# Six fused layers on eight cores: dummy matmuls planned after the real work, new ranks in the order lists, strict alternation of the last experts

## The chip, the cores and the metric

The program runs on all 8 cores of one Trainium2 chip, one launch. Each core takes 8 of the 64 batch items and computes all six layers on them; the cores exchange nothing. The time is that of the slowest core, in microseconds (us).

## What is computed

The reference, cut to its six residual layers (`ln` is a layer norm; shapes are for the whole batch, x is 64 x 64 x 128 and ctx 64 x 128 x 128, all fp32):

```python
x = x + softmax((ln(x) @ Wq.T + bq) @ (ctx @ Wk.T + bk).T / 32) @ ctx     # cross attention
h = ln(x)                                                                  # three gated recurrent layers
for l in range(3):
    c = conv_b[l] + causal_conv4(h, conv_w[l])
    r, i = sigmoid(c @ wr[l].T + br[l]), sigmoid(c @ wi[l].T + bi[l])
    a = sigmoid(log_a[l]) ** (8 * r)
    h = rmsnorm(scan(a, sqrt(clip(1 - a * a, 1e-6)) * (i * c)) @ wo[l].T, norm_w[l])
x = x + rmsnorm(h, norm_out_w)
xn = ln(x)                                                                 # experts choose their tokens
g, idx = top_k(softmax(xn @ gate_w.T).T, 16)                               # 8 experts, 16 of 64 tokens each
x = x + scatter_add(idx, g * (silu(xn[idx] @ w_gate.T) * (xn[idx] @ w_up.T)) @ w_down.T)
q = heads16(ln(x)); k, v = heads16(ctx), heads16(ctx)                      # masked, 16 heads of 8
x = x + softmax(mask(q @ k.T) / sqrt(128)) @ v @ fc
xp, gate = split(ln_affine(x) @ W_in.T + b_in)                             # state space layer, E = 256, N = 16
c = silu(causal_conv4(xp))
u = (c @ W_c.T + b_c) * sigmoid(c @ W_d.T + b_d)
x = x + (x + (ssm_scan(u) * sigmoid(gate)) @ W_out.T + b_out)              # the layer adds x itself too
w = top2_softmax(ln_affine(x) @ router.T + rb)                             # each token: 2 of 8 experts
x = x + sum_e w[e] * (gelu(ln_affine_e(x) @ w1[e] + b1[e]) @ w2[e] + b2[e])
```

## The kernel before

A core's 512 rows (8 items of 64 tokens) are 4 tiles of 128 rows, taken as two halves, 0 and 1, of 2 tiles. `chip.x` (in the trace `c_x`) holds the running x in on-chip memory from the first load to the store. There are three stages: `stage_front` (cross attention and the recurrent layers; its tiles have names that begin with `a_`), `stage_experts0` (the experts that choose tokens; `c_` tiles), and `stage_back` (16-head attention, state space layer, the last 8 experts; `d_` tiles). Weights are loaded once, during the front.

What sets the order. The front and the back are each described as a table of tasks: a name such as ("prob", k), its engine, a length in us, and the tasks that it needs. `plan()` is a list scheduler: at each step it takes, of the tasks that can start soonest, the one with the highest rank (the length of the way to the end, plus a hand-set number from the tables `EARLIER_FRONT` and `EARLIER`, one for each half). Its output is one list. TensorE (PE), ScalarE (ACT), VectorE (DVE) and GpSimd (POOL) each walk this list and issue their own tasks in its order; semaphores do the waiting. So the planned times decide only who goes before whom on an engine. `stage_experts0` has its order written out by hand.

Dummies. `keep_warm` (line 252) is a 128x512 bf16 matmul on an identity that computes nothing wanted; its result goes to a bank that is free then. In the lists it is the task "warm". Before, 300 of them in the front (0.3 us each) and 500 in the back (0.22 us) are tasks of rank -1000, so that `plan()` sets one wherever nothing else can start on PE; those behind the last real task in question are dropped. 140 stay in the front's list and 80 in the back's. By hand there are more: 4 at the end of the front (`SEAM_WARMERS`), 7 (`KEY_WARMERS`) ahead of the transpose of the experts' key at line 873, 2 (`TAIL_WARMERS`) at the end of the first experts.

The experts' seam. After the front's last norm, the affinities are transposed (L547), VectorE picks each expert's 16 tokens in a chain of small operations and makes `c_key`; PE transposes it (L873), gathers rows by matmuls with a selection matrix (L885), and multiplies them by the gate and up weights (L912).

The end of the front. `a_xc` (L791) is the last recurrent output of a half, times the norm weight; PE transposes it back (L540), L796 adds it to x, and a layer norm (L189 to L210, `c_norm`) makes `c_xn`, which PE transposes at L506 for the logits at L511.

The back. For each half and each of its units, `energy` (L1351, L1357) gives scores, DVE takes the maximum (`top`, L1671), ACT makes `d_prob` (L1541) in pieces of four 128x128 blocks, PE transposes them (`probT`, L1366), and `attend` (L1376) and `turn` (L1385) follow. `drive` (L1441) is the state space layer's projection. In the last experts `up` of half u and expert e is 12 matmuls, since fp32 products are split into three rounds: L1489, L1490, L1491. ACT's four Gelu pieces (L1604) make `d_h`; `down` (L1504) is 8 matmuls for the two tiles of the half; DVE adds a tile's answers times its routing weight to x (`answers`, L1780). The 16 ups and downs are numbered i = 8u + e. Banks: down i writes `bank_y[i % 2]`, both tiles side by side, and signals once at its end (semaphore `y_ps`), which DVE waits for. Then x goes out by DMA.

An fp32 matmul runs as two passes, so the trace shows 16 matmul records for the 8 of a down.

## Time and profile before

| | us |
|---|---|
| median of 3 runs | 226.62 (226.2 to 229.36) |
| the profiled execution, its own time | 226.75 |
| span of its slowest core (core 0) | 225.0 |
| around the span (226.75 - 225.0) | 1.75 |
| spans of the 8 cores | 221.5 to 225.0 |

The span runs from a core's first to its last instruction. Busy is the time in which an engine had an instruction under way. PE is TensorE's matmuls, PEld its weight loads; PEclk is the clock granted to TensorE as a share of 2.4 GHz, so that 0.5 is the lower level of 1.2 GHz. A releaser, written `[idle <-engine tile line]` behind a row, is what ended the idle time before it. Dummies count as busy: a high busy share of PE says nothing here of how much wanted work there is.

### The profile page before, as it was taken

The page shows a single profiled execution, that of the slowest core. Times are in us where ns is not written, and L with a number is a line of the kernel's source. Part 1 is how long each engine was busy: PE and PEld are TensorE (multiplying, and loading weights), DVE is VectorE, ACT ScalarE, POOL GpSimd, SP SyncE. Part 2 cuts the span into 40 slices and gives each one's busy share as a digit, 9 for nine tenths or more (in the row PEclk, how much of TensorE's full clock was granted, in tenths as well). Part 3 has the DMA queues.
Part 4 walks back from the last instruction along what each step waited for, and adds up shares of the span by engine and source line. Part 5 has one row for each costly group of instructions (what it writes and reads, how often), then busy time and mean ns, then how long its engine had stood idle before and what let it go on. Part 6 is the DMA issues. An engine that isn't in the chain of part 4 may idle for free.

```text
span 225.0 us, 4217 instructions; the slowest of 8 cores (221.5 to 225.0 us)
## 1 busy us (share of the span) xinstructions
PE 206.4 (92%) x1513; PEld 153.1 (68%) x1513; DVE 135.3 (60%) x428; ACT 125.5 (56%) x350; POOL 34.7 (15%) x78
## 2 busy tenths in 40 slices
PE   5898989898985899988999999999999999999992
PEld 2353534353443899974766677655899999999992
DVE  1358878987657146226748586967893762636312
ACT  3352877969424233334899577850875537554650
POOL 4500000000001991000019620003200010000000
PEclk9999999999999599999999999999999999999999
DMA  6999999920000000000000000000000000000000
GB/s 125 248 318 340 333 333 344 341 90 3 0 0 1 0 4 0 3 0 1 3 0 0 3 0 4 1 3 0 0 3 0 0 4 0 23 3 0 3 1 23
DMA packets 2925, 14.40 MB, mean 64 GB/s; under 512 B 325, under 2 KB 1621, under 8 KB 2136
## 3 DMA queue, kind: packets, MB, share of 16 engines
q1 hardware_dynamic: 2616, 13.74, 19.3%
q10 hardware_dynamic: 288, 0.39, 0.6%
q8 instruction: 12, 0.20, 0.4%
q14 instruction: 9, 0.07, 0.1%
HBM read 13.87 MB, written 0.26 MB: 63 GB/s over the span
## 4 chain that ended last, share of the span: by engine, by line
PE 48%; DVE 3%; ACT 1%; issue 1%; DVEq 0%; ACTq 0%
PE d_bk L1504 13%; PE d_bk L252 7%; PE d_bk L1489 4%; PE d_bk L1441 3%; PE d_bk L1491 3%; PE d_bk L1490 3%; PE d_bk L1366 3%; PE d_bk L1357 3%; PE d_bk L1376 2%; DVE d_xc L1705 1%; PE d_bk L1385 1%; ACT d_h L1604 1%; PE d_bk L1351 1%; PE d_bk L1454 1%; PE d_bk L1419 1%; PE d_bk L1319 1%
## 5 line engine op out<-in xcount | busy, mean ns | idle before, releaser
L252 PE MATMUL a_bk<-c_ident_b 128*128 128x512 bf16 x144 | 38.3, 397 | 2.4 <-POOL c_ident_b L657 2.4
L1604 ACT ACTIVATE d_h<-d_bk,c_w 128x256 f32<-128x256 f32 x64 | 25.1, 476 | 19.9 <-PE d_bk L1491 19.9
L1504 PE MATMUL d_bk<-c_w,d_h 128*128 128x128 f32 x256 | 30.2, 275 | 0.0
L1504 PEld LDWEIGHTS d_bk<-c_w,d_h 128*128 128x128 f32 x256 | 29.6, 192 | 0.1
L252 PEld LDWEIGHTS a_bk<-c_ident_b 128*128 128x128 bf16 x144 | 14.4, 102 | 16.2 <-POOL c_ident_b L657 2.4
L252 PE MATMUL d_bk<-c_ident_b 128*128 128x512 bf16 x80 | 21.9, 380 | 0.6 <-PEq L813 0.6
L1489 PE MATMUL d_bk<-d_fT_hi,c_w_hi 128*128 128x256 f32 x64 | 19.7, 307 | 0.9 <-ACT d_h L1604 0.9
L1541 ACT ACTIVATE d_prob<-d_bk,d_negtop 128x128 f32<-128x128 f32 x64 | 17.8, 379 | 3.6 <-DVE d_negtop L1671 3.6
L1491 PE MATMUL d_bk<-d_fT_hi,d_w_lo 128*128 128x256 f32 x64 | 18.0, 281 | 0.0
L1490 PE MATMUL d_bk<-d_fT_lo,c_w_hi 128*128 128x256 f32 x64 | 17.9, 280 | 0.0
L1780 DVE SCALAR_TENSOR_TENSOR c_x<-d_bk,d_comb,c_x 128x128 f32<-128x128 f32 x32 | 9.7, 346 | 10.5 <-PE d_bk L1504 10.3
L1078 DVE TENSOR_TENSOR c_h<-c_silu,c_u 128x512 f32<-128x512 f32 x8 | 5.5, 688 | 14.8 <-PE c_u L912 14.8
L1671 DVE TENSOR_REDUCE d_negtop<-d_bk 128x4 f32<-128x512 f32 x16 | 10.5, 685 | 5.5 <-PE d_bk L1357 5.4
L1489 PEld LDWEIGHTS d_bk<-d_fT_hi,c_w_hi 128*128 128x128 f32 x64 | 12.1, 189 | 1.9 <-issue 1.8
L252 PEld LDWEIGHTS d_bk<-c_ident_b 128*128 128x128 bf16 x80 | 7.7, 100 | 6.7 <-issue 2.3
L1490 PEld LDWEIGHTS d_bk<-d_fT_lo,c_w_hi 128*128 128x128 f32 x64 | 12.1, 189 | 0.1
L1491 PEld LDWEIGHTS d_bk<-d_fT_hi,d_w_lo 128*128 128x128 f32 x64 | 12.1, 188 | 0.0
L1633 POOL TENSOR_TENSOR d_w_lo<-c_w,c_w_hi 128x512 fp32r<-128x512 f32 x8 | 9.9, 1277 | 13.4 <-DVE c_qd L1667 13.4
L1739 DVE CAST d_fT_hi<-d_fT_e 128x256 fp32r<-128x256 f32 x16 | 4.6, 290 | 10.6 <-ACT d_fT_e L1589 10.5
L912 PE MATMUL c_g<-c_xe,c_gate 128*128 128x128 f32 x64 | 9.4, 295 | 0.6 <-DVE c_xe L1043 0.6
L1366 PE MATMUL d_bk<-c_ident,d_prob 128*128 128x128 f32 x64 | 9.8, 276 | 0.0
L912 PE MATMUL c_u<-c_xe,c_up 128*128 128x128 f32 x64 | 9.3, 293 | 0.0
(296 smaller groups left out, 417.3 us busy)
## 6 DMA issues: line engine op xcount, KB each, us to landing
c_w<-ffn_w SPq DMA_DIRECT2D x2, 2048.0 KB, 19.7
c_gate<-ffn_gate SPq DMA_DIRECT2D x1, 2048.0 KB, 27.8
c_up<-ffn_up SPq DMA_DIRECT2D x1, 2048.0 KB, 33.4
c_down<-ffn_down SPq DMA_DIRECT2D x1, 2048.0 KB, 37.9
c_w<-pack SPq DMA_DIRECT2D x1, 1223.0 KB, 12.0
c_w<-pack SPq DMA_DIRECT2D x1, 594.0 KB, 10.5
c_ctx_n<-ctx SPq DMA_DIRECT2D x1, 512.0 KB, 8.5
c_x<-x SPq DMA_DIRECT2D x2, 128.0 KB, 3.6
```

Source lines behind the costliest of these rows:

```text
L252: nc.tensor.matmul(bank[:].rearrange("p (i k) -> p i k", k=P), eye, eye.unsqueeze(1).broadcast_to([P, 4, P]), start=True, stop=True)
L912: last = nc.tensor.matmul(dst[:, n * COLS:(n + 1) * COLS], w[:, e, n * P:(n + 1) * P], tokens, start=True, stop=True)
L1366: last = nc.tensor.transpose(bank_e[k % 4][:, i * P:(i + 1) * P], prob[:, k % 2, i, :], chip.ident[:])
L1489: nc.tensor.matmul(bank, chip.w1_hi[:, e, inner], fT_hi[:, i % 2, :], start=True, stop=False)
L1490: nc.tensor.matmul(bank, chip.w1_hi[:, e, inner], fT_lo[:, i % 2, :], start=False, stop=False)
L1491: last = nc.tensor.matmul(bank, w1_lo[:, e, inner], fT_hi[:, i % 2, :], start=False, stop=True)
L1504: last = nc.tensor.matmul(bank_y[i % 2][:, t * D:(t + 1) * D], h[:, i % 2, m, t * P:(t + 1) * P], chip.w2[:, e * M + m, :], start=(m == 0) ...
L1541: last = nc.scalar.activation(prob[:, k % 2, i, :], bank_e[k % 4][:, i * KV:(i + 1) * KV], ACT.Exp, bias=negtop[:, k, i:i + 1])
L1604: nc.scalar.activation(h[:, i % 2, m, :], pair(bank_h[m // 2])[:, m % 2, :], ACT.Gelu, bias=chip.weight("b1")[:, e * M + m:e * M + m + 1]) ...
L1633: nc.gpsimd.tensor_tensor(w1_lo[:, k, :], chip.w1[:, k, :], chip.w1_hi[:, k, :].bitcast(F32), ALU.subtract).then_inc(w1_ready, 1)
L1671: nc.vector.tensor_reduce(negtop[:, k, :], bank_e[k % 4][:].rearrange("p (i k) -> p i k", k=KV), AX_X, ALU.max, negate=True).then_inc(negt ...
L1780: last = nc.vector.scalar_tensor_tensor(row, bank_y[i % 2][:, t * D:(t + 1) * D], comb_w[:, u, at:at + 1], row, ALU.mult, ALU.add)
```

## The change

The dummies are planned last. `plan()` now orders the real tasks alone; then `filled()` looks at the gap that the plan leaves on PE before each PE task and puts max(int((gap - 0.11) / 0.22), 0) dummies there, in the front from ("zeros", 0) to ("c_logits", 1), in the back from ("d_stats", 0) to ("down", 0, 1). The front's list now has 143 dummies in place of 140, the back's 45 in place of 80; in the back they stand in 16 places, before in 29. The rank tables of the back are new, as are some lengths (`probT_copy`, `attend`, `turn`, `top`), and a table `LAGS_BACK` sets to 0 the planned hop between certain tasks. `EARLIER_FRONT` stays. A need is added: from i = 5 on, down i-1 comes behind up i, so that PE's order is up 5, down 4, up 6, down 5 and so on. `KEY_WARMERS` goes from 7 to 12, `TAIL_WARMERS` from 2 to 1. And the very last down writes its second tile to another bank (`bank_s`), with a signal of its own for each tile, so that DVE can add the first while PE works on the second.

```diff
-    rank = {name: -1000.0 if name[0] == "warm" else way[name] + earlier(name) for name in tasks}
+    rank = {name: way[name] + earlier(name) for name in tasks}
...
+def filled(tasks, planned, first, last):
+
+    order, end = planned
+    free, filling, out = end[first], False, []
+    for name, start in order:
+        if tasks[name][0] == "PE":
+            if filling:
+                out += [("warm", 0)] * max(int((start - free - WARMER / 2) / WARMER), 0)
+            filling = (filling or name == first) and name != last
+            free = end[name]
+        elif not filling and name == first:
+            filling = True
+        out.append(name)
+    return out
...
-WARMERS_FRONT = 300
+WARMER = 0.22
-KEY_WARMERS = 7
+KEY_WARMERS = 12
...
-TAIL_WARMERS = 2
+TAIL_WARMERS = 1
...
-EARLIER = ({"drive": 40, "prob": 176, "probT": -120, ...
+EARLIER = ({"prob": 3, "down": -29, "best": 38, ...
+LAGS_BACK = {("gelu", "up"): -0.41, ("up", "gelu"): -0.58, ("up", "down"): 0.0, ("down", "up"): 0.0, ("attend", "attend"): 0.0,
...
+    for i in range(5, HALVES * E1):
+        tasks[("down", (i - 1) // E1, (i - 1) % E1)][2].append(("up", i // E1, i % E1))
...
+        answers_of = lambda i, t: (bank_s if t and i == HALVES * E1 - 1 else bank_y[i % 2])[:, t * D:(t + 1) * D]
...
-                    last.then_inc(y_ps, 1)
+                        if t == TPH - 1 or i == HALVES * E1 - 1:
+                            last.then_inc(y_ps, 1)
...
+                        if t and i == HALVES * E1 - 1:
+                            dve.wait_ge(y_ps, i + 2)
```

How the lists move the instructions, at three places. In the changed file line numbers are larger: by 12 in the front's stages, by 14 in most of the back's.

VectorE, end of the front, in the kernel before. `c_stats` to `c_xn` is the norm of half 0; the second `a_xc` and `c_x` rows are half 1's:

```order
L796 TENSOR_TENSOR c_x<-a_bk,c_x 128x256
L189 BN_STATS c_stats<-c_x 128x6 x2
L192 COPY c_spare<-c_stats 128x1
L194 BN_AGGR c_mv<-c_stats 128x2 x2
L210 TENSOR_SCALAR c_xn<-c_x,c_mv,c_rstd 128x128 x2
L791 SCALAR_TENSOR_TENSOR a_xc<-a_bk,c_both_nw,a_sig 128x256
L796 TENSOR_TENSOR c_x<-a_bk,c_x 128x256
```

The same in the changed kernel:

```order
L808 TENSOR_TENSOR c_x<-a_bk,c_x 128x256
L189 BN_STATS c_stats<-c_x 128x6 x2
L192 COPY c_spare<-c_stats 128x1
L194 BN_AGGR c_mv<-c_stats 128x2 x2
L803 SCALAR_TENSOR_TENSOR a_xc<-a_bk,c_both_nw,a_sig 128x256
L210 TENSOR_SCALAR c_xn<-c_x,c_mv,c_rstd 128x128 x2
L808 TENSOR_TENSOR c_x<-a_bk,c_x 128x256
```

Half 1's output row now stands ahead of half 0's `c_xn`; on ACT the two operations that they wait for (L634 and L202, L203) are swapped in the same way.

PE, first attention units of the back, in the kernel before (`d_prob` rows are probT, `d_probT` rows attend, `c_ident_b` rows dummies):

```order
L252 MATMUL d_bk<-c_ident_b 128x512 x3
L1366 MATMUL d_bk<-c_ident,d_prob 128x128 x4
L252 MATMUL d_bk<-c_ident_b 128x512 x3
L1366 MATMUL d_bk<-c_ident,d_prob 128x128 x4
L1376 MATMUL d_bk<-d_probT,c_v 18x128 x4
L252 MATMUL d_bk<-c_ident_b 128x512
L1366 MATMUL d_bk<-c_ident,d_prob 128x128 x4
L252 MATMUL d_bk<-c_ident_b 128x512 x3
L1366 MATMUL d_bk<-c_ident,d_prob 128x128 x4
```

The same in the changed kernel:

```order
L268 MATMUL d_bk<-c_ident_b 128x512 x2
L1380 MATMUL d_bk<-c_ident,d_prob 128x128 x4
L268 MATMUL d_bk<-c_ident_b 128x512 x2
L1380 MATMUL d_bk<-c_ident,d_prob 128x128 x4
L1390 MATMUL d_bk<-d_probT,c_v 18x128 x4
L1380 MATMUL d_bk<-c_ident,d_prob 128x128 x4
L268 MATMUL d_bk<-c_ident_b 128x512 x2
L1380 MATMUL d_bk<-c_ident,d_prob 128x128 x4
```

One dummy fewer stands ahead of each of these four transposes. Further on, the dummies ahead of the first drive go from 5 to 0.

PE, the last experts, in the kernel before. The x16 row is two downs in a row; between it and the next x16 row stand 24 rows of L1489 to L1491, two ups:

```order
L1489 MATMUL d_bk<-d_fT_hi,c_w_hi 128x256
L1490 MATMUL d_bk<-d_fT_lo,c_w_hi 128x256
L1491 MATMUL d_bk<-d_fT_hi,d_w_lo 128x256
L1504 MATMUL d_bk<-c_w,d_h 128x128 x16
L1489 MATMUL d_bk<-d_fT_hi,c_w_hi 128x256
L1490 MATMUL d_bk<-d_fT_lo,c_w_hi 128x256
```

The same in the changed kernel, where an x8 row is one down and 12 rows, one up, stand between two of them:

```order
L1503 MATMUL d_bk<-d_fT_hi,c_w_hi 128x256
L1504 MATMUL d_bk<-d_fT_lo,c_w_hi 128x256
L1505 MATMUL d_bk<-d_fT_hi,d_w_lo 128x256
L1518 MATMUL d_bk<-c_w,d_h 128x128 x8
L1503 MATMUL d_bk<-d_fT_hi,c_w_hi 128x256
L1504 MATMUL d_bk<-d_fT_lo,c_w_hi 128x256
```

Up and down now take turns to the end, where before they came in twos.

## Rows read from the trace of the kernel before

**Rows 1.** The page's head, and PE's line of busy times.

```profile
span 225.0 us, 4217 instructions; the slowest of 8 cores (221.5 to 225.0 us)
...
PE 206.4 (92%) x1513; PEld 153.1 (68%) x1513; DVE 135.3 (60%) x428; ACT 125.5 (56%) x350; POOL 34.7 (15%) x78
```

**Rows 2.** Span and mean granted clock of single cores.

```profile
core 0: 225.0 us, clock 0.985
...
core 2: 224.4 us, clock 0.992
...
core 4: 221.5 us, clock 1.000
```

**Rows 3.** Core 0, a stretch: length, busy by engine, PEclk, DMA share, GB/s.

```profile
72.00:79.00 7.00, 6.16 (x36) 5.81 (x36) 1.62 (x6) 1.37 (x3) 6.02 (x6) 0.52 0.00 0
```

**Rows 4.** Core 0, timeline of PE at the seam: start, duration, line, count.

```profile
68.15 1.67 PE L252 MATMUL c_y<-c_ident_b 128*128 128x512 bf16 x7 [0.62 <-PEq L364]
71.27 0.30 PE L873 MATMUL c_x<-c_ident,c_key 128*128 128x128 f32 x1 [1.45 <-DVE c_key L1032]
...
75.03 2.04 PE L912 MATMUL c_g<-c_xe,c_gate 128*128 128x128 f32 x8 [0.65 <-DVE c_xe L1043]
```

**Rows 5.** Core 4, the same place.

```profile
70.64 0.30 PE L873 MATMUL c_x<-c_ident,c_key 128*128 128x128 f32 x1 [1.45 <-DVE c_key L1032]
...
73.49 1.13 PE L912 MATMUL c_g<-c_xe,c_gate 128*128 128x128 f32 x8 [0.64 <-DVE c_xe L1043]
```

**Rows 6.** Core 0, the last work of DVE.

```profile
219.32 0.61 DVE L1780 SCALAR_TENSOR_TENSOR c_x<-d_bk,d_comb,c_x 128x128 f32<-128x128 f32 x2 [4.71 <-PE d_bk L1504]
221.11 0.61 DVE L1780 SCALAR_TENSOR_TENSOR c_x<-d_bk,d_comb,c_x 128x128 f32<-128x128 f32 x2 [1.18 <-PE d_bk L1504]
```

**Rows 7.** Core 4, the last work of DVE.

```profile
217.57 0.61 DVE L1780 SCALAR_TENSOR_TENSOR c_x<-d_bk,d_comb,c_x 128x128 f32<-128x128 f32 x2 [1.18 <-PE d_bk L1504]
```

**Rows 8.** Core 2, PE's start: first dummies, first matmul on the context.

```profile
2.44 3.89 PE L252 MATMUL a_bk<-c_ident_b 128*128 128x512 bf16 x10 [2.44 <-POOL c_ident_b L657]
8.80 1.82 PE L472 MATMUL a_bk<-c_ctx_t,c_w 128*128 128x512 f32 x2 [2.47 <-DMA c_ctx_t<-ctxT]
```

**Rows 9.** Core 4, the same matmul.

```profile
6.94 1.10 PE L472 MATMUL a_bk<-c_ctx_t,c_w 128*128 128x512 f32 x2 [0.29 <-DMA c_ctx_t<-ctxT]
```

**Rows 10.** Core 0, timeline at the end of the front, ACT and DVE.

```profile
59.96 0.20 ACT L203 ACTIVATE c_rstd<-c_ve 128x2 f32<-128x2 f32 x1
60.07 0.40 ACT L634 ACTIVATE a_sig<-a_sig 128x256 f32<-128x256 f32 x1
60.20 0.60 DVE L210 TENSOR_SCALAR c_xn<-c_x,c_mv,c_rstd 128x128 f32<-128x128 f32 x2 [0.65 <-ACT c_rstd L203]
60.72 0.48 DVE L791 SCALAR_TENSOR_TENSOR a_xc<-a_bk,c_both_nw,a_sig 128x256 f32<-128x256 f32 x1
```

**Rows 11.** Core 0, PE's timeline at the first attention units.

```profile
110.89 0.81 PE L252 MATMUL d_bk<-c_ident_b 128*128 128x512 bf16 x3
111.54 0.60 PE L1366 MATMUL d_bk<-c_ident,d_prob 128*128 128x128 f32 x4
```

**Rows 12.** Core 0, ACT's timeline there: the first 16 pieces of `d_prob`.

```profile
110.08 4.38 ACT L1541 ACTIVATE d_prob<-d_bk,d_negtop 128x128 f32<-128x128 f32 x16 [0.57 <-DVE d_negtop L1671]
```

**Rows 13.** Core 0, PE's timeline at the first drive.

```profile
141.74 1.24 PE L252 MATMUL d_bk<-c_ident_b 128*128 128x512 bf16 x5
143.09 2.00 PE L1441 MATMUL d_bk<-d_xc,c_w 128*128 128x256 f32 x8
```

**Rows 14.** Core 0, PE's timeline in the last experts.

```profile
177.92 1.95 PE L1504 MATMUL d_bk<-c_w,d_h 128*128 128x128 f32 x16
179.71 0.61 PE L1454 MATMUL d_bk<-c_w,d_xp 128*128 128x128 f32 x4
...
210.24 3.73 PE L1504 MATMUL d_bk<-c_w,d_h 128*128 128x128 f32 x32
...
215.76 0.36 PE L1489 MATMUL d_bk<-d_fT_hi,c_w_hi 128*128 128x256 f32 x1 [0.38 <-ACT d_h L1604]
...
217.27 3.73 PE L1504 MATMUL d_bk<-c_w,d_h 128*128 128x128 f32 x32
```

**Rows 15.** Core 0, two stretches; the second is the sum from 180 to 220 us.

```profile
159.00:182.00 23.00, 23.00 (x179) 22.22 (x178) 16.24 (x55) 14.93 (x39) 0.36 (x2) 1.00 0.00 1
...
sum 40.00, PE 39.07 PEld 38.13 DVE 17.91 ACT 22.32 POOL 1.01; mean PE 9.77 PEld 9.53 DVE 4.48 ACT 5.58 POOL 0.25
```

More of the change, by code:

```diff
@@ L243, in plan @@
         free[engine] = end[name] = starts[name] + length
-        order.append(name)
+        order.append((name, starts[name]))
         waiting.remove(name)
-    return order
+    return order, end
+def filled(tasks, planned, first, last):
[11 more added lines that the diff above has]
+    return out
 def keep_warm(nc, chip, bank):
@@ L346, in front_order @@
     add("deltas", 0, "ACT", 0.7, ("gate1", 0, 2))
-    for k in range(WARMERS_FRONT):
-        add("warm", k, "PE", 0.3, ("zeros", 0))
     earlier = lambda n: -100.0 if n[0] in ("fold_w", "folded", "deltas") else EARLIER_FRONT[min(n[1], 1)].get(n[0], 0.0)
-    order = plan(tasks, earlier)
-    last = order.index(("c_logits", HALVES - 1))
-    return [name for at, name in enumerate(order) if name[0] != "warm" or at < last]
+    return filled(tasks, plan(tasks, earlier), ("zeros", 0), ("c_logits", HALVES - 1))
 def stage_front(chip, a):
@@ L1200, in back_order @@
             add("answers", u, "DVE", 0.61, ("down", u, e), ("weights", u), earlier("answers", 1) if e else ("b2_add", u), e=e)
-    for k in range(WARMERS_BACK):
-        add("warm", k, "PE", 0.22, ("d_stats", 0))
     for e in range(E1):
@@ L1206, in back_order @@
             tasks[("up", u, e)][2].append(("w1_lo", e))
-    order = plan(tasks, lambda name: EARLIER[min(half_of(name), 1)].get(name[0], 0.0), {("gelu", "up"): -0.41, ("up", "gelu"): -0.58})
-    last = order.index(("down", 0, 1))
-    return [name for at, name in enumerate(order) if name[0] != "warm" or at < last]
+    for i in range(5, HALVES * E1):
+        tasks[("down", (i - 1) // E1, (i - 1) % E1)][2].append(("up", i // E1, i % E1))
+    order = plan(tasks, lambda name: EARLIER[min(half_of(name), 1)].get(name[0], 0.0), LAGS_BACK)
+    return filled(tasks, order, ("d_stats", 0), ("down", 0, 1))
 def stage_back(chip, out_dram):
```

21 lines of the change are left out of this document (11 added, 10 removed).

## The prediction, made before the changed kernel had run

> **What bounds the kernel now.** I began with the page's head and PE's busy line [rows 1]: the span is 225.0 us and PE is busy for 206.4 of it, 92%. The page is to be read with care here, since dummies count as busy. So I asked three other views what ends last. First the spans of the cores [rows 2]: all run the same program, and yet core 4 needs 221.5 where core 0 needs 225.0. The reader should see the second column: core 4's clock is 1.000, core 0's 0.985. The windows show where the clock was missing [rows 3]: from 72 to 79 us core 0 had 0.52, the lower level, and the 7 x 0.48 = 3.4 us that it lacks there are all that its mean of 0.985 lacks (0.015 x 225). Of the other cores, five fell at the same place (in part or whole), and cores 2 and 4 did not. Then the timelines of PE, stage by stage. Up to 159 us PE has gaps filled with dummies, and waits for ACT and DVE; from 159 to 182 us it is busy all the time [rows 15] with wanted work, so what is gained ahead of it carries through to the end; in the last experts it alternates between dense work and short waits for Gelu [rows 14]. The end is PE's last down, one addition on DVE, and the store [rows 6].
>
> **The seam: twelve dummies in place of seven.** On core 0 seven dummies take 1.67 us from 68.15, and then PE idles 1.45 us until the key is there at 71.27 [rows 4]. Five more cost 5 x 1.67/7 = 1.2 us and would end at 68.15 + 1.67 + 1.2 = 71.0, ahead of 71.27: the work that hides them is DVE's chain of maxima, and nothing wanted is delayed unless that chain gets 0.3 us shorter. What they may buy is the clock. From the key's transpose to the last addition core 0 takes 221.11 - 71.27 = 149.84 us [rows 4, 6], core 4 takes 217.57 - 70.64 = 146.93 [rows 5, 7]. The difference, 2.9 us, is the price of the half-clock stretch: to the first gate matmul it is 3.76 against 2.85, and that matmul group takes 2.04 against 1.13. Core 4 had the same waits before the transpose and kept its clock, so the pattern stands near the edge, and idle time ahead of the transpose that falls from 1.45 to about 0.3 should put it on the safe side. I take -2.9 for the cores that fell; the bounds are 0 (it falls all the same) and -2.9. Core 2 gains nothing here.
>
> **The end of the front.** Half 1's output (L791) stands on DVE behind half 0's norm (L210), which waits for ACT's L203 until 60.20, and starts at 60.72; its own input, ACT's L634, stands behind L203 [rows 10]. With both swapped, L634 no longer waits for the norm's two, and L791 can run at about 60.2, and half 1's chain, which is the later one and leads to the logits, moves up by 60.72 - 60.20 = 0.5 us. Half 0's norm is put back by as much (0.48), and has room, because half 1's own norm comes over 3 us behind it. Value -0.5, bounds -0.6 and 0. At the very start the list has three more dummies than the ten of before, ahead of the first context matmul: at the 0.42 us of that cold stretch (3.89 or 4.45 us for ten, [rows 8]) up to 0.4 us of delay on a core whose context is there early, as core 4's (0.29 us of wait, [rows 9]), and none on core 2, where PE waits 2.47 us for it. On core 0 and core 2 I take 0.
>
> **The back's middle, dummies and ranks.** ACT makes the first sixteen pieces of `d_prob` in 4.38 us from 110.08, so the first four are done at about 110.08 + 4 x 4.38/16 = 111.2 [rows 12]; PE transposes them at 111.54, because its third dummy, started at the latest, ran until then [rows 11]. That is 0.3 us late, of which about 0.05 is the way of a signal. A dummy that is one too many costs up to its pace of 0.22 us (three from 110.89 to 111.54, [rows 11]). The first drive on the other hand starts at 143.09 behind five dummies [rows 13], and they end just when its input comes, so that taking all five away gives nothing there. There are 29 places with dummies in the back before and 16 after. If each lost half a dummy, 0.11, on the path, the most is 29 x 0.11 = 3.2; the 13 places that vanish give 1.4. Not each of them lies on the path, since ACT and DVE have runs of their own there; the least is 0. And the new ranks move units against each other, for which no row gives a price; they could cost as much. I take -1.0, somewhat below the 13 places, bounds 0 and -3.2.
>
> **Alternation of ups and downs.** Before, downs and ups come in twos: each x32 row begins 7.03 us after the last (210.24, 217.27, [rows 14]). In such a pair PE waits 0.38 us for Gelu between the first and the second up, because `d_h` has two buffers and the second up's bank is only free when ACT has come to it. One down costs 179.71 - 177.92 = 1.79, one up 217.27 - 215.76 = 1.51 (the second up of the pair, [rows 14]); two of each need 6.6. So taking turns can save 7.03 - 6.6 = 0.4 to 0.46 for each pair, if ACT keeps pace: its Gelu of an up (1.57 us) must then fit beside an up and a down, 3.3 us, which leaves it room. Of the five pairs from 182 us on, two are bare; in the three others a transposition, logits or their like stand between the ups and hide part of the wait: there I take 0.24, 0.1 and 0.1. Sum -1.4; bounds -0.9 (the bare pairs alone) and -2.2 (0.44 in all five). Read from busy times: from 180 to 220 us matmuls leave 0.93 of 40 us idle, weight loads 1.87 [rows 15], so that my 1.4 lies between. The Trainium skill, "Perfetto Trace Analysis", section "Identifying the Most-Contended Engine", says that the busy time of matmuls is a bad measure because they are pipelined, and that the share of weight loads is to be read; by that the ceiling of this term is 1.9, by the matmul row 0.9, and the sum would change by -0.5 or +0.5. What is new in the order is the wait: up i+1 stands ahead of down i, and needs its bank free of Gelu i-1, which is long done by then.
>
> **Last tile and tail.** Both tiles' additions wait for the whole last down and take 0.61 us in a row from 221.11 [rows 6]. With a signal for each tile the first addition runs during PE's second tile, and one of two is left behind it: -0.3. One dummy fewer at the end of the first experts: 0 to -0.2, taken as 0.
>
> **The sum.** Orders and tail on every core: -0.5 - 1.0 - 1.4 - 0.3 = -3.2. Core 0: 225.0 - 3.2 - 2.9 = 218.9, and with the 1.75 around the span 220.65. Core 2, which had no fall at the seam but got its context late and ran its first matmuls on it at 1.82 in place of 1.10 us [rows 8, 9]: 224.4 - 3.2 = 221.2, and 222.95 with what lies around. The slowest of eight cores lies between: one core of eight began like core 2 in the one execution that is shown, and others will begin a little later than core 0. I take the middle, **221.8 us**. The profiled execution (226.75) stands at the median (226.62), so nothing is to be shifted.
>
> **Rivals.** First, the clock falls at the seam all the same on one core or more. For it: cores 0 and 4 had the same waits ahead of the transpose [rows 4, 5], and what decided between them isn't seen. Against it: more than half of the idle time goes. Time: 225.0 - 3.2 + 1.75 = 223.55. Chance 0.15. Second, the new orders give nothing: the late dummies were hidden by ACT and DVE, and what PE saves in the last experts returns as a wait for Gelu or for DVE's additions. For it: DVE and ACT, busy 60% and 56% on the whole, are what PE waits for in the middle. Against it: the dense 23 us from 159 [rows 15] hand on each gain made before. Only the seam and the last tile count then: core 0 at 225.0 - 2.9 - 0.3 + 1.75 = 223.55, core 2 at 224.4 - 0.3 + 1.75 = 225.85, the middle 224.7. Chance 0.18. Third, slower: the back has 45 dummies in place of 80, and none ahead of the drive where five ran. If the clock falls in the back in such places, each fall costs what the seam's did, 2.9 us. It takes two to eat up the gain: (226.75 - 221.8)/2.9 = 1.7; three, on one core, give 221.8 + 8.7 = 230.5. For it: PE's sequence is thinner in just the stretch that had full clock. Against it: core 0 fell nowhere but at the seam, and the gaps that lose dummies are of half a us. Chance 0.04. Last, more than I see: all terms at their far ends (-0.6, -3.2, -2.2, -0.3, that is -6.3) would give 225.0 - 2.9 - 6.3 + 1.75 = 217.6 on core 0; a half of the way there is 219.3. Chance 0.05. The rest, 0.58, is the forecast's own case, 220.65 to 222.95.
>
> **How the numbers follow.** The range reaches from 219.3 to 225.2: the main case, the first rival, most of the second and half of the last. A measurement of this kernel tells about 2% from no change, that is 4.5 us: 222.1 and 231.2 are the borders. Of the main case about four fifths lie under 222.1, as does the last case: 0.47 + 0.05 = 0.52 faster. Three of four chances of the third rival stay below 231.2, so slower by over 2% has 0.02, and the rest, 0.46, lies within.
>
> **What would show it.** In the changed profile: every core's clock near 1.00 from 72 to 79 us, the gate matmuls at 1.1 us, and some 147 us from the key's transpose to the last addition less the gain of the back; DVE's output row of half 1 ahead of the norm; no wait for Gelu in the last experts, and a down every 3.3 us; probT starting 0.05 to 0.2 us behind its pieces; one addition, half of 0.61 us, behind the last matmul. It would be wrong if the clock falls somewhere new, if the transposes still start late behind ACT, or if the slowest core is one whose data came late.

## The result, and the profile after

The changed kernel takes 218.5 us, the median of 4 runs (218.05 to 218.66); the ratio to the kernel before is 0.961, interval 0.951 to 0.970. The forecast was 221.8 with a range that ended at 219.3: the direction was right, the time fell out below the range. In some executions cores of a die run at a lowered clock for long stretches; these are left out of the times, a kernel that had no others has no time here, and only stretches at an undisturbed clock are compared.

The profiled execution took 218.05 us, its slowest core 216.3. First the cores, span and mean clock:

```profile
core 0: 214.6 us, clock 1.000
core 1: 215.9 us, clock 0.998
...
core 7: 216.3 us, clock 0.990
```

Two things are to be seen beside [rows 2]. The spans of all eight lie within 1.7 us, where they had 3.5. And core 0, at full clock all the way, needs 214.6 where core 4 of before, also at full clock, needed 221.5: 6.9 us that have nothing to do with the clock. The forecast had 3.2 for them.

The seam of core 0 in the changed kernel, PE's timeline (start, duration, line, count):

```profile
66.17 2.75 PE L268 MATMUL c_y<-c_ident_b 128*128 128x512 bf16 x12 [0.62 <-PEq L376]
69.29 0.30 PE L885 MATMUL c_x<-c_ident,c_key 128*128 128x128 f32 x1 [0.37 <-DVE c_key L1044]
72.15 1.13 PE L924 MATMUL c_g<-c_xe,c_gate 128*128 128x128 f32 x8 [0.65 <-DVE c_xe L1055]
```

The twelve dummies end 0.37 us ahead of the key, as forecast, and the gate matmuls run at 1.13 ([rows 4] had 2.04). Core 7, the slowest, fell all the same, its gate matmuls and its window behind them:

```profile
72.30 2.05 PE L924 MATMUL c_g<-c_xe,c_gate 128*128 128x128 f32 x8 [0.64 <-DVE c_xe L1055]
```

```profile
72.00:75.50 3.50, 3.20 (x15) 3.23 (x16) 0.23 (x2) 0.67 (x2) 3.28 (x4) 0.52 0.00 0
75.50:79.00 3.50, 3.50 (x33) 3.50 (x33) 1.48 (x3) 1.19 (x2) 3.23 (x5) 0.99 0.02 5
```

Its half clock lasts half as long as that of [rows 3], some 3.4 us in place of 6.8.

The other milestones on core 0: the second context matmul and the two transpositions for the logits, the back's first transposition, the first up, and downs near the end:

```profile
8.67 1.02 PE L484 MATMUL a_bk<-c_ctx_t,c_w 128*128 128x512 f32 x2
...
62.30 0.44 PE L518 MATMUL a_bk<-c_ident,c_xn 128*128 128x128 f32 x2
...
100.54 0.44 PE L1333 MATMUL d_bk<-c_ident,c_xn 128*128 128x128 f32 x2 [0.63 <-DVE c_xn L210]
...
151.42 0.36 PE L1503 MATMUL d_bk<-d_fT_hi,c_w_hi 128*128 128x256 f32 x1
...
201.00 1.95 PE L1518 MATMUL d_bk<-c_w,d_h 128*128 128x128 f32 x16
204.19 1.95 PE L1518 MATMUL d_bk<-c_w,d_h 128*128 128x128 f32 x16
207.40 3.73 PE L1518 MATMUL d_bk<-c_w,d_h 128*128 128x128 f32 x32
```

And of the kernel before, core 4, at the same places:

```profile
8.70 1.10 PE L472 MATMUL a_bk<-c_ctx_t,c_w 128*128 128x512 f32 x2 [0.28 <-DMA c_ctx_t<-ctxT]
...
63.65 0.44 PE L506 MATMUL a_bk<-c_ident,c_xn 128*128 128x128 f32 x2 [0.28 <-DVE c_xn L210]
...
101.88 0.44 PE L1319 MATMUL d_bk<-c_ident,c_xn 128*128 128x128 f32 x2 [0.42 <-DVE c_xn L210]
...
155.78 0.36 PE L1489 MATMUL d_bk<-d_fT_hi,c_w_hi 128*128 128x256 f32 x1
...
213.73 3.73 PE L1504 MATMUL d_bk<-c_w,d_h 128*128 128x128 f32 x32
```

From such rows, core by core, comes the table on which all that follows rests. Over the cores of these two kernels each interval repeats within 0.25 us:

| interval on one core, us | before | after | forecast | measured |
|---|---|---|---|---|
| front: end of the last context matmul to end of the last transposition for the logits | 54.3 | 53.0 | -0.5 | -1.3 |
| from there to the key's transpose | 6.56 | 6.56 | 0 | 0 |
| seam: key's transpose to the back's first transposition, at full clock | 31.25 | 31.24 | 0 | 0 |
| the same with half clock for 6.8 us, or 3.4 us | 34.15, 32.8 | never, 32.8 | -2.9 | -2.9 to a core without a fall, -1.35 to one with 3.4 us |
| middle: from there to the first up | 53.9 | 50.9 | -1.0 | -3.0 |
| last experts: from there to the end of the last down | 61.7 | 59.7 | -1.4 | -2.0 |
| last addition behind it | 0.72 | 0.39 | -0.3 | -0.33 |
| last addition to the span's end | 3.32 | 3.10 | | -0.22 |

Without the clock that is -6.85 where -3.2 was forecast, and +0.3 from a later start, below. The end, DVE on core 0, answers to [rows 6]: the last addition is of one tile.

```profile
210.34 0.35 DVE L1797 SCALAR_TENSOR_TENSOR c_x<-d_bk,d_comb,c_x 128x128 f32<-128x128 f32 x1 [0.28 <-PE d_bk L1518]
211.16 0.35 DVE L1797 SCALAR_TENSOR_TENSOR c_x<-d_bk,d_comb,c_x 128x128 f32<-128x128 f32 x1 [0.47 <-PE d_bk L1518]
```

### The profile page after: what moved, and what is told of

It reads as the page before. It is cut to its first block, busy times and chain, and to the rows that moved or that the text cites. A ratio compares the mean times of both kernels' runs of the same rounds, so it can differ in the third digit from the quotient of the medians.

```text
span 216.3 us, 4160 instructions; the slowest of 8 cores (214.6 to 216.3 us)
## 1 busy us (share of the span) xinstructions
PE 200.6 (93%) x1485; PEld 148.8 (69%) x1485; DVE 135.3 (63%) x428; ACT 125.4 (58%) x350; POOL 34.3 (16%) x78
## 4 chain that ended last, share of the span: by engine, by line
PE 43%; ACT 5%; DVE 4%; issue 1%; ACTq 0%
PE d_bk L1518 13%; PE d_bk L1503 4%; PE d_bk L1505 4%; PE d_bk L1504 3%; PE d_bk L268 3%; PE d_bk L1380 3%; PE d_bk L1455 2%; PE d_bk L1371 2%; ACT d_prob L1556 2%; PE d_bk L1390 2%; ACT c_qd L1548 1%; PE d_bk L1333 1%; PE d_bk L1399 1%; PE d_bk L1468 1%; PE d_bk L1365 1%
## 5 line engine op out<-in xcount | busy, mean ns | idle before, releaser
L268 PE MATMUL a_bk<-c_ident_b 128*128 128x512 bf16 x147 | 39.2, 399 | 2.4 <-POOL c_ident_b L669 2.4
L1518 PE MATMUL d_bk<-c_w,d_h 128*128 128x128 f32 x256 | 31.1, 275 | 0.0
L268 PEld LDWEIGHTS a_bk<-c_ident_b 128*128 128x128 bf16 x147 | 14.9, 103 | 17.4 <-issue 3.2
L268 PE MATMUL d_bk<-c_ident_b 128*128 128x512 bf16 x45 | 12.3, 379 | 0.8 <-PEq L825 0.8
L1754 DVE CAST d_fT_hi<-d_fT_e 128x256 fp32r<-128x256 f32 x16 | 4.7, 292 | 11.8 <-ACT d_fT_e L1604 11.6
L189 DVE BATCH_NORM_STATS2 c_stats<-c_x 128x6 f32<-128x128 f32 x24 | 5.8, 283 | 6.6 <-DMA c_x<-x 5.8
L1380 PEld LDWEIGHTS d_bk<-c_ident,d_prob 128*128 128x128 f32 x64 | 6.9, 140 | 3.7 <-ACT d_prob L1556 3.3
```

The costliest lines, as they stand in the source:

```text
L268: nc.tensor.matmul(bank[:].rearrange("p (i k) -> p i k", k=P), eye, eye.unsqueeze(1).broadcast_to([P, 4, P]), start=True, stop=True)
L1380: last = nc.tensor.transpose(bank_e[k % 4][:, i * P:(i + 1) * P], prob[:, k % 2, i, :], chip.ident[:])
L1518: last = nc.tensor.matmul(answers_of(i, t), h[:, i % 2, m, t * P:(t + 1) * P], chip.w2[:, e * M + m, :], start=(m == 0), stop=(m == M - 1))
```

## The experiments

**Twelve dummies alone, and seven again.** Edits, one in the kernel before, one in the changed kernel:

```diff
-KEY_WARMERS = 7
+KEY_WARMERS = 12
...
-KEY_WARMERS = 12
+KEY_WARMERS = 7
```

> The kernel before with twelve dummies ahead of the key's transpose in place of seven, and nothing else. Theory A (the clock fall at the seam is the dummies' matter and costs 2.9 us): every core shows 1.00 from 72 to 79 us, the spans draw together at 221.5 to 223, and the time is about 224, that is 2.5 to 3 us under the kernel before. Rival B (the falls hang on how the whole program lies against the clock, not on these dummies): some cores still show about 0.52 there, and the time stays near 226.5.

> The changed kernel with seven dummies ahead of the key's transpose again. Theory A: most cores fall to about 0.52 for some 7 us behind the transpose and the time is 2.5 to 3 us above the changed kernel's 218.5, about 221.2. Rival B: the rest of the change alone keeps the clock up, and the time is 218.3 to 219.

With twelve in the kernel before, the times were 224.4 and 225.67, a ratio of 0.988 to the kernel before with the interval 0.971 to 1.005, so that the times alone don't tell it from no change. The cores do:

```profile
core 0: 224.0 us, clock 0.999
core 1: 221.2 us, clock 1.000
...
core 5: 223.8 us, clock 0.992
```

Six of eight lie at 221.2 to 221.6, which is core 4 of before. Core 5 fell for 3.4 us, core 0 is late for a reason of its own (its context matmuls, below). With seven in the changed kernel the one time was 219.47, and in the profile six of eight cores took 34.1 to 34.2 us from the key's transpose to the back, one 32.7, one 31.25. Core 0:

```profile
69.53 0.30 PE L885 MATMUL c_x<-c_ident,c_key 128*128 128x128 f32 x1 [1.45 <-DVE c_key L1044]
72.38 2.05 PE L924 MATMUL c_g<-c_xe,c_gate 128*128 128x128 f32 x8 [0.64 <-DVE c_xe L1055]
```

Theory A holds for the mechanism in both directions: 2.9 us for a long fall, and twelve dummies end the long ones. They leave short ones of 1.6 us on some cores. That is why the time of the changed kernel with seven lies only 1.0 us above 218.5, where I had expected 2.7: its slowest cores have a long fall, those of the changed kernel a short one, and 34.15 - 32.8 = 1.35.

**The lists, whole.** In the changed kernel the front's or the back's list was replaced by that of before, dummies included:

```diff
-    ORDER = front_order()
+    ORDER = front_order_before()
...
-    ORDER = back_order()
+    ORDER = back_order_before()
```

> The changed kernel with the front's list as it was (its order and its 140 dummies); seam, back and experts as changed. In the traces an undisturbed core goes from the first context matmul to the logits' transposition of half 1 in 54.3 us before and in 53.0 after. If that is the list's doing, this kernel is 1.2 to 1.4 us slower than the changed one, about 219.8; if it was only the later arrival of the data that made the stretch look shorter, it is within 0.4 us of it.

> The changed kernel with the back's list as it was (order, 80 dummies, ups and downs in twos); front, seam and the last tile's own bank as changed. By the milestones of the two traces the back's list is worth 3.0 us between its first transposition and the first up, and 2.0 us from there to the last down: 5.0 us, so about 223.5. If the prediction's terms were right (1.0 and 1.4), it is 2.4 us, about 220.9, and the rest has to be found elsewhere.

Front: 54.3 us on its cores in place of 53.0, so the list is worth 1.3; it has no time. (One core, whose context came late, took 55.1.) Its well-fed cores have spans of 215.4, near those of the changed kernel, since they end their context matmuls some 0.4 us sooner. Back: 223.54 to 223.81 us; 53.9 and 61.7 us are back, 5.0 us in all. The measured 5.0 is what theory said, and the forecast's 2.4 is refuted.

**The back: its order or its dummies?** One kernel keeps the new order of real tasks and sets dummies by the old rule, the other keeps the order of before and counts dummies by the new rule. In both the list is timed anew in its given order:

```diff
+        if engine == "PE" and filling:
+            if rule == "greedy":
+                while ready > at + 0.02:
+                    out.append(("warm", 0))
+                    at += length
+            else:
+                out += [("warm", 0)] * max(int((ready - at - 0.11) / 0.22), 0)
```

> The changed kernel with its new order of real tasks in the back, but dummies set by the old rule, wherever PE is planned free. An undisturbed core of the changed kernel goes from the back's first transposition to the first up in 50.9 us, one of the kernel before in 53.9. Theory A (the 3.0 us are the new ranks' order): 50.9 to 51.3 here. Rival B (they come from the fewer dummies): about 53.5, close to before. The forecast's view, a dummy's delay at a dozen places, would be about 52.

> The mirror image: the back's real tasks in the order of before (ups and downs in twos as well), with dummies counted by the new rule from the gaps of that order. Theory A (order): 53.5 to 53.9 us from the back's first transposition to the first up, and a core's span about 0 to 0.4 us under that of the run with the whole list of before (undisturbed cores 219 to 221). Rival B (dummies): about 51 us.

The new order with the old dummies (77 of them) takes 53.05 us to the first up, the old order with the new dummies (48) 51.2. With both old (80) it is 53.9, with both new (45) 50.9. The one time of each is 221.11 and 221.22. So of the 3.0 us, 2.7 come with the dummies alone and 0.85 with the order alone. The two don't add up to 3.0; that both remove some of the same lateness would explain it, but no run shows that. Rival B it was, more than I had given it. The step itself can be seen, since the two kernels with the old order run the same real work. With the old dummies, first attention units, core 0:

```profile
105.91 0.81 PE L268 MATMUL d_bk<-c_ident_b 128*128 128x512 bf16 x3
106.56 0.60 PE L1526 MATMUL d_bk<-c_ident,d_prob 128*128 128x128 f32 x4
107.00 0.81 PE L268 MATMUL d_bk<-c_ident_b 128*128 128x512 bf16 x3
107.64 0.60 PE L1526 MATMUL d_bk<-c_ident,d_prob 128*128 128x128 f32 x4
```

With the new dummies, the same place (L1552 is the same transposition):

```profile
105.31 0.38 PE L268 MATMUL d_bk<-c_ident_b 128*128 128x512 bf16 x1
105.69 0.66 PE L1552 MATMUL d_bk<-c_ident,d_prob 128*128 128x128 f32 x4
106.19 0.59 PE L268 MATMUL d_bk<-c_ident_b 128*128 128x512 bf16 x2
106.73 0.66 PE L1552 MATMUL d_bk<-c_ident,d_prob 128*128 128x128 f32 x4
```

The reader should subtract the back's first transposition (100.42 and 100.05): the first transposition of `d_prob` comes 0.5 us sooner, 0.22 of it gained at the scores ahead of it. Followed on through the two traces, the lead grows at 13 places in all, these two included, by 0.13 to 0.44 us, 3.25 together. It is 0.9 some 11 us behind the back's first transposition, 2.0 at 28 us, 2.4 at 44 us. It falls back by about 0.1 at six places, and ends at 2.7.

**Still fewer dummies,** in the back alone:

```diff
-            out += [("warm", 0)] * max(int((start - free - WARMER / 2) / WARMER), 0)
+            out += [("warm", 0)] * max(int((start - free - 0.33) / WARMER), 0)
```

> The changed kernel with still fewer dummies in the back: one goes into a planned gap only where 0.33 us are left beside it, in place of 0.11. Theory A (what helped was that no dummy is late, and the changed kernel still has some that are): 50.4 to 50.8 us from the back's first transposition to the first up, in place of 50.9. Rival B (none is late any more): 50.9, no change. Rival C (too few of them): the clock falls somewhere between 100 and 150 us and a core takes 1.5 us more or worse.

29 dummies are left in the back. 50.9 us on all cores, and no fall between 100 and 150 us: rival B, nothing more is to be had there. Times 218.54 and 219.09, the same as the changed kernel.

**Taking turns alone,** in the kernel before: each down from number 4 on is moved behind the next up.

```diff
+    for i in range(5, HALVES * E1):
+        up, down = ("up", i // E1, i % E1), ("down", (i - 1) // E1, (i - 1) % E1)
+        if ORDER.index(down) < ORDER.index(up):
+            ORDER.remove(down)
+            ORDER.insert(ORDER.index(up) + 1, down)
```

> The kernel before with only the order of downs changed: from number 4 on each stands behind the next up, as in the changed kernel. From the first up to the last addition an undisturbed core of before takes 62.4 us, one of the changed kernel 60.1. Theory A (taking turns gives what the forecast said, 1.4 us): 61.0. Rival B (it gives the whole 2.0 beside the 0.3 of the last tile): 60.4. Rival C (it gives nothing without the rest): 62.4.

60.48 us from the first up to the last addition on all eight cores, 1.9 less than 62.4, all of it ahead of the end of the last down (59.76 for 61.69): rival B. The times, 223.62 and 224.28, are a ratio of 0.986 with the interval 0.971 to 1.001, so that here too it is the stretch that tells, not the time. With the last tile's own bank on top of it the changed kernel has 60.1. Downs there:

```profile
191.47 1.95 PE L1509 MATMUL d_bk<-c_w,d_h 128*128 128x128 f32 x16
194.80 1.95 PE L1509 MATMUL d_bk<-c_w,d_h 128*128 128x128 f32 x16
198.44 2.02 PE L1509 MATMUL d_bk<-c_w,d_h 128*128 128x128 f32 x16
201.72 1.95 PE L1509 MATMUL d_bk<-c_w,d_h 128*128 128x128 f32 x16
```

**The front: order, dummies, or the one swap that was costed?** The same two mixtures for the front, and a third kernel with the front's list of before in which only half 1's last output goes ahead of half 0's norm:

```diff
+    for early, late in ((("norm", 1, 2), ("c_norm", 0)), (("rs", 1, 2), ("c_rstd", 0)), (("zT", 1), ("c_x", 0))):
+        ORDER.remove(early)
+        ORDER.insert(ORDER.index(late), early)
```

> The changed kernel with its new order of real tasks in the front (half 1's output ahead of half 0's norm), but dummies by the old rule, wherever PE is planned free. From the end of the last context matmul to the last transposition for the logits (L506 before) the changed kernel takes 53.0 us, the kernel before 54.3. Theory A (the swapped order gives the 1.3 us, of which the forecast had 0.5): 53.0 to 53.2. Rival B (later dummies gave it): about 54.0.

> The mirror image for the front: real tasks in the order of before, dummies by the new rule. Theory A (order): 54.1 to 54.3 us from the end of the last context matmul to the last transposition for the logits. Rival B (dummies): 53.0 to 53.2. In the back it was the dummies (51.2 of 53.9 to 50.9 with the old order), so B is a little likelier here, though the swap alone should be worth 0.5.

> The changed kernel with the front's list of before, its dummies too, except that half 1's last output goes ahead of half 0's norm, on VectorE, ScalarE and PE alike, as in the changed kernel. The whole new order of the front was worth 1.3 to 1.6 us. Theory A (this swap is worth the 0.5 that the forecast gave it, the rest comes from the other swaps of single tasks in the recurrent layers): 53.8 from the end of the last context matmul to the last transposition for the logits. Rival B (the swap is the whole gain): 53.0. Rival C (it gives nothing by itself): 54.3.

New order, old dummies (139): 52.85 us, and 217.44 for its one time. Old order, new dummies (154, more than the 140 of before): 54.5 to 54.6, and 219.2. Here it is the order, the opposite of the back, and not what I held likelier. The swap alone: 54.1 to 54.3, beside 54.3 to 54.5 before, so next to nothing. Its trace shows both halves of that. DVE, core 0, half 1's output and the two norms:

```profile
57.41 0.42 DVE L938 TENSOR_TENSOR c_x<-a_bk,c_x 128x256 f32<-128x256 f32 x1 [0.64 <-PE a_bk L682]
...
59.38 0.48 DVE L933 SCALAR_TENSOR_TENSOR a_xc<-a_bk,c_both_nw,a_sig 128x256 f32<-128x256 f32 x1 [0.68 <-ACT a_sig L776]
59.80 0.60 DVE L210 TENSOR_SCALAR c_xn<-c_x,c_mv,c_rstd 128x128 f32<-128x128 f32 x2
```

PE behind it:

```profile
61.83 1.67 PE L268 MATMUL a_bk<-c_ident_b 128*128 128x512 bf16 x7
63.34 0.38 PE L648 MATMUL a_bk<-c_ident,c_xn 128*128 128x128 f32 x2
```

The output comes 1.97 us behind half 0's sum, where before it was 2.46 (58.26 to 60.72), the 0.5 of the forecast. But the seven dummies in front of the next transposition run to 63.34, while DVE made `c_xn` at 62.32 to 62.9, some 0.4 us before: they eat it up. In the changed kernel there are five dummies at this place, and the transposition starts at 62.30, 0.06 us behind `c_xn`. The other 0.8 us were gained ahead of this place: half 0's sum starts 47.82 us behind the context matmuls on core 0 before (58.26 - 10.44), 47.04 after (56.73 - 9.69). Ahead of it the two orders differ by other swaps of single tasks of VectorE and ScalarE, in the attention and the recurrent layers; which of them count, no run tells apart.

**The start.** The changed kernel with ten dummies in place of thirteen at the very start, and the kernel before with thirteen:

```diff
+    for _ in range(3):
+        ORDER.remove(("warm", 0))
...
+    for k in range(3):
+        ORDER.insert(ORDER.index(("a_k", 0)), ("warm", k))
```

> The changed kernel with ten dummies at the very start in place of thirteen. Theory A (the three more hold the clock up where the context comes late): the median core is 0 to 0.4 us shorter than the changed kernel's 215.6, since its first context matmul may start sooner, but a core whose context is late shows a fallen clock between 9 and 13 us and a span of 218 to 220. Rival B (the early fall is the order's doing, or chance): no core is above 217.

> The kernel before with thirteen dummies at the very start in place of ten, and nothing else. Theory A (three more bridge the wait for a late context, so that PE does not run at half pace until 12 us): the first two context matmul groups end by 11.3 us on all eight cores, while a well-fed core ends them at 9.7 to 10.3 in place of 9.0 to 9.8; the slowest cores of an execution, 227 to 228 us in some executions of before, are at most 225.5. Rival B (the slow start is the data's alone): cores that end them at 12 us or later are seen here too.

Ten dummies, context late, core 4 of the first kernel:

```profile
2.43 4.45 PE L268 MATMUL a_bk<-c_ident_b 128*128 128x512 bf16 x10 [2.43 <-POOL c_ident_b L671]
7.81 2.05 PE L486 MATMUL a_bk<-c_ctx_t,c_w 128*128 128x512 f32 x2 [0.93 <-DMA c_ctx_t<-ctxT]
```

Thirteen dummies, context later still, core 1 of the changed kernel:

```profile
2.43 5.16 PE L268 MATMUL a_bk<-c_ident_b 128*128 128x512 bf16 x13 [2.43 <-POOL c_ident_b L669]
8.77 1.10 PE L484 MATMUL a_bk<-c_ctx_t,c_w 128*128 128x512 f32 x2 [1.17 <-DMA c_ctx_t<-ctxT]
```

With ten, PE is still at the lower pace here (2.05 for 1.10) when the context comes, and ends with it at 12.0; with thirteen it has reached the higher, and ends at 10.9. Over the profiled executions on all chips but the last one below, 5 of 48 cores with ten dummies ended these matmuls at 12.0 to 12.7 us, and none of 72 with thirteen later than 11.2; the median went from 9.6 to 9.9. A late context alone doesn't do it: of 8 cores with ten dummies whose first context matmul started at 7.8 us or later, 5 ran it at 1.8 to 2.05 us and 3 at 1.10; of 23 such cores with thirteen, none took over 1.28.

The first kernel has no time; its core of the rows above took 216.8 us, less than the 218 to 220 that I had said. The profile of the second has all eight cores at 8.8 to 9.95 us, but no context came late in it, so that it doesn't put theory A to the test; its times, 226.24 to 226.82, don't differ from before, since its falls at the seam set the slowest core. So it is the count over all kernels that speaks for theory A. I had expected a recorded fall between 9 and 13 us, and on the late core of the first kernel there is none: PEclk is 1.00 throughout, beside a matmul at half pace. In the kernel before, core 2 does have one. Its ten dummies took 3.89 us, so the pace had begun to rise [rows 8], then PE waited 2.47 us, and this is its window behind that:

```profile
9.00:15.00 6.00, 5.88 (x23) 2.77 (x23) 1.88 (x11) 2.79 (x7) 2.89 (x17) 0.72 1.02 308
```

The 0.28 x 6 = 1.7 us that it lacks there are all that its mean clock of 0.992 [rows 2] lacks. So a late core can be slow in two ways: its clock has not risen yet and no record says so, or it rose and fell again.

**What is left at the seam.** Two dummies more, in the 0.65 us of waiting ahead of the first gate matmul (below "gate2"); and the same together with the front's new order and old dummy rule, eleven at the start ("gate2_front"):

```diff
+            for _ in range(2):
+                keep_warm(nc, chip, bank_y[1])
             pe.wait_ge(chip.ffn0_in, 16 * 3)
```

> The changed kernel with two more dummies between the token gather at the seam and the first gate matmul, where PE waits 0.65 us. In the changed kernel one core of eight still fell to half clock there for 3.4 us, and took 1.6 us longer (32.8 for 31.2 from the key's transpose to the back's first transposition); in the runs since, it was up to three of eight. Theory A (idle time between the key's transpose and the gate matmuls is what is left of the cause): no core takes more than 31.4 there, and the slowest core comes down by 0.5 to 1.5, the time to 217.0 to 218.0. Rival B (the falls are as frequent as before): 218.5. Rival C (the two dummies delay the gate matmul): all cores at 31.5 or more.

> The two things that the runs point to, together: two dummies ahead of the first gate matmul, and the front's new order with dummies by the old rule (eleven at the start). Expected by their parts: 52.85 us in place of 53.0 in the front, no fall at the seam, and cores whose context is there early start about 0.4 us sooner: spans of 213.7 to 215.3, time 217.0 against 217.5 for the seam's dummies alone and 218.5 for the changed kernel. Rival: late contexts set the slowest core now, since eleven dummies bridge less than thirteen, and the time is 217.5 to 218.5.

gate2 took 217.51 (217.29 to 217.65, 4 runs), and no core fell; the gate matmul is not delayed (31.25 us on every core). On the same chip the kernel with still fewer dummies in the back, which falls at the seam like the changed one, took 218.54 and 219.09. gate2_front has no time, but 20 of its cores that can be compared have a median span of 214.35, those of gate2 214.8, of the changed kernel 215.65. So the three ran once more, one after the other, on one chip:

> The changed kernel once more, as the measure for the two that follow on the same chip: 218.1 to 218.7, with a partial fall of the clock at the seam (3.4 us at half clock) on one to three cores of eight.

> Two dummies ahead of the first gate matmul, again: 217.3 to 217.7, no fall on any core. If the 1.0 us against the changed kernel came from the chip and not from the two dummies, the two are equal here.

> Both findings together again: its undisturbed cores had a median span of 214.35 where the kernel with only the seam's dummies has 214.8, so 217.0 us. Rival: late contexts set the slowest core, and the time is 217.5 or more.

On this chip all was some 4 us longer, all cores with a mean clock near 0.97, the kernel before at 231.25 too, so that all three times are above what I had expected. The changed kernel took 223.08 (222.84 to 223.88), gate2 222.45 (221.77 to 223.06), gate2_front 221.21 (220.97 to 221.51). The ratios to before are 0.967 (0.959 to 0.975), 0.963 (0.954 to 0.971) and 0.957 (0.951 to 0.964). The intervals of the first two overlap: that gate2 is the faster rests on its cores, not on its times here. In the profiles four of the changed kernel's eight cores fell at the seam for 3.4 us, none of the others' sixteen.

The longer time doesn't lie everywhere. On this chip the front and the middle take their usual 53.0 and 50.9 us; the stretch behind the key's transpose takes 33.3 to 33.6 us without a fall (31.25 elsewhere) and the last experts 61.3 to 62.5 (59.7). Core 3 of the changed kernel, from the seam on:

```profile
79.00:110.00 31.00, 28.72 (x236) 25.57 (x235) 14.31 (x40) 12.28 (x34) 5.12 (x11) 0.91 0.00 1
110.00:150.00 40.00, 37.88 (x384) 25.99 (x382) 30.95 (x78) 30.94 (x98) 12.02 (x14) 1.00 0.01 2
150.00:182.00 32.00, 31.82 (x218) 28.29 (x218) 22.28 (x82) 17.59 (x44) 3.92 (x10) 0.92 0.00 1
182.00:215.00 33.00, 33.00 (x287) 32.95 (x287) 14.17 (x54) 20.20 (x51) 0.00 (x0) 0.99 0.02 6
```

The clock is lowered in two stretches, down to 0.81 from 85 to 95 us on this core, and back at 0.99 in the last one, where PE is busy without a gap. Why there and not here, no run shows. At the seam, core 3 in the changed kernel:

```profile
72.47 1.95 PE L924 MATMUL c_g<-c_xe,c_gate 128*128 128x128 f32 x8 [0.64 <-DVE c_xe L1055]
```

The same with the two dummies:

```profile
71.69 0.60 PE L268 MATMUL c_y<-c_ident_b 128*128 128x512 bf16 x2
72.40 1.13 PE L926 MATMUL c_g<-c_xe,c_gate 128*128 128x128 f32 x8
```

What gate2_front adds over gate2 on this chip, 1.2 us, is more than the 0.15 in the front and the 0.3 to 0.4 at the start explain: two cores of gate2's profile ended their context matmuls at 11.4 and 11.6 us, and none of gate2_front's after 10.55. Whether that is more than the luck of the data's arrival stays open.

## Why the prediction failed

On the core that sets the time, by the table: the orders and the tail gave 6.85 us where the forecast had 3.2, so 3.65 more. The seam gave it 1.35 in place of 2.9, 1.55 less. No core stood out by its late start, which the forecast had put in at 221.8 - 220.65 = 1.15. Together 221.8 - 3.65 + 1.55 - 1.15 = 218.55, as measured. So the miss of 3.3 us would have been near 5 if the seam had given what was forecast.

**What bounds the kernel** was read rightly: gains ahead of the dense stretch [rows 15] carried through to the end in full: with the back of the changed kernel, the middle takes 50.9 us and the last experts 59.7 whatever was changed in the front or at the seam, on every chip but the last.

**The seam** was right in price (2.9 forecast, 34.15 - 31.25 = 2.9 measured) and place, but the term was wrong for the slowest core, which gained 1.35. It missed that the key's transpose is not the last idle place there: short falls of 1.6 us stay on one core of eight in the profile, on up to four in other runs, until the wait ahead of the gate matmul is filled too. [rows 4] show that wait, 0.65 us, and the forecast did not price it.

**The middle is the step that failed most:** "I take -1.0, somewhat below the 13 places". The mechanism was right (a dummy started at the latest delays the transposition behind it, [rows 11, 12]), its size wrong, 3.0 for 1.0. The forecast gave each place half a dummy, 0.11, and took off from that because not all lay on the path. The runs show 0.13 to 0.44 at each of 13 places, 0.25 in the mean, and of the 3.25 us so gained only 0.5 are lost again on the way: nearly all of it is on the path. The likely reason, which no run isolates, is that PE, ACT and DVE hand the same units to each other in turn, so that a delay of one is a delay of all. The new ranks, which "could cost as much", gave 0.85 alone and 0.3 on top of the dummies. What I said of the drive [rows 13] was right: five dummies gone, and PE waits for its input 1.1 us idle.

**Taking turns** gave 1.9 alone and 2.0 in the whole, for 1.4. The sum of one down and one up, 1.79 + 1.51 = 3.3, was too long: without waits two downs stand 3.19 us apart (204.19 - 201.00). The up's length held; the down's 1.79 was read up to a matmul of another kind, and ahead of an up it is 1.70 (202.70 - 201.00 on core 0 after). From down to down the two bare pairs gave 0.61 and 0.63, for 0.44 to 0.46, and the three with other work between 0.76 together, for the 0.24, 0.1 and 0.1 I took. The measured 2.0 lies beyond both rows that I had taken for ceilings, the weight loads' 1.87 idle us and the matmuls' 0.93, and nearer to the first.

The Trainium skill, "Perfetto Trace Analysis", section "Identifying the Most-Contended Engine", has it that the busy time of matmuls is not a good measure because they are pipelined, and that of weight loads is to be read. Here that was the better row. After the change, from 170 to 210 us on core 0, both rows are full:

```profile
sum 40.00, PE 40.00 PEld 39.95 DVE 18.77 ACT 23.75 POOL 0.88; mean PE 10.00 PEld 9.99 DVE 4.69 ACT 5.94 POOL 0.22
```

**The front** had one swap costed, at 0.5, and "bounds -0.6 and 0"; 1.3 were measured. The swap moved its output by 0.5 as said, but with the seven dummies of before behind it 0.4 of that is lost again; the rest lay in swaps that the forecast didn't look at.

**The start** was costed at "0 to +0.4" and a late core at no gain. The cost is real, 0.3 at the median. What was missed is the other side: core 2's first context matmuls ran at 1.82 [rows 8] since its clock fell to half behind PE's wait of 2.47 us. The two groups took 1.82 and 1.83 us for 1.10 each, 1.45 of the 2.9 us that it needed above core 4, and three more dummies shorten such a wait. The forecast carried core 2's whole lateness over to the changed kernel, and stood 1.15 us above the well-fed core for it, where the changed kernel's eight lie within 1.7 us of each other, the slowest by its fall at the seam.

**The last tile** gave 0.33, as forecast, and 0.22 more behind the addition. On core 0 the stores' issue now starts 0.79 us ahead of the end of the last addition (210.72, 211.51), before 0.23 (221.49, 221.72). That the 0.22 come from there is likely, and not shown by a run.

**The rivals:** none came true. The first (falls at the seam all the same) did so in part. The last, "all terms at their far ends", with 0.05, lay nearest: the front and the last tile came out beyond their far ends, the middle and the turns within 0.2 us of them. All had been held down by the same caution.

## What to carry to other kernels

A filler instruction on an in-order engine is free only if it ends before the real work is ready. One rounded up instead of down can cost its whole length wherever engines hand work to each other in turn, and a dozen such places add up to microseconds. Filler pays where it bridges a wait that would lower or not yet raise the clock, and that is to be looked at for each wait of a stretch and on every core: the time is that of the one that was unlucky. When every term of a sum rests on the same caution (so much hidden, so much off the path), the terms err together, and the range should be set with the sum of the far ends in view.

## What was not expected of the hardware

- The same program shows at the seam, on eight cores of one execution, no fall, one of 3.4 us and one of 6.8 us of half clock, at 0, 1.6 and 2.9 us. Which core gets which is not the program's alone; how long PE was idle before moves the odds (in each profile six or seven of eight cores fell with 1.45 us ahead of the key, none to four with 0.37, and none of 32 cores in four profiles when the 0.65 behind it was filled as well).
- At the program's start PE runs at the lower pace without a recorded fall: ten dummies take up to 4.45 us, 0.44 each, where twelve at the seam take 2.75, 0.23 each. With thirteen in place of ten, no core of 72 was still at the lower pace when its context came late.
- On one chip all cores had a mean clock of 0.970 to 0.974 also in the kernels with no fall at the seam. The lack is not spread out: on core 3 of the changed kernel the granted clock is 0.81, a value between the two levels, from 85 to 95 us, and 1.00 from 110 to 150. It costs some 4 us for the whole.
